# A four-layer image network on one core: the scan stage's 3x3 convolution as nine shifted matmuls, residual additions by identity matmuls, background work at other units

### What is the reference?

```python
# t: (64, 784, 96) tokens; DI = 192, N = 16 states, RANK = 6, K = 4 directions
xz = layernorm(t, norm1_g, norm1_b) @ in_proj_w.T + in_proj_b
xi, z = split(xz, 2)                                  # 192 channels each
xi = silu(conv3x3_depthwise(xi, conv_w, padding=1) + conv_b)
xs = [xi by rows, xi by columns, both reversed]
dt, Bs, Cs = projections of xs                        # dt through softplus
h_t = h_(t-1) * exp(dt_t * A) + dt_t * B_t * x_t      # for 784 t, 16 states, 4 directions
y = sum_n h_t * C_t + Ds * xs                         # directions put back in order and summed
t = t + (layernorm(y) * out_norm_g + out_norm_b) * silu(z) @ out_proj_w.T + out_proj_b
t = t + gelu(layernorm(t, norm2) @ mlp_w1.T + mlp_b1) @ mlp_w2.T + mlp_b2
```

### Which lines change?

The input projection of the 192 convolved channels and the depthwise convolution become one set of nine matmuls per output: weight `wf[:, k, :]` is the projection times tap k of the convolution, and the moving operand is a shifted window of the normalised input, which VectorE's layer norm writes into the inside of a zero-bordered image `xp`. Row 97 of `xp` holds ones inside and zeros in the border and carries the projection's bias. ScalarE then adds the convolution's bias while it moves the result out of PSUM. The two residual additions become an identity matmul at the head of the accumulation. The scale and shift of the output norm go from VectorE to ScalarE. The ring of C rows has six buffers instead of eight. Nearly all background steps have new unit numbers. `cen` has its own tile, where it shared one with the padded image; the init builds `wf`.

```diff
-RC = 8
+RC = 6
@@ scan_init_dve
+            e.memset(xp[:, :, :, :], 0.0).then_inc(S["b_vec"], 1)
+            e.memset(xp[96:97, :, 1:HW + 1, 1:HW + 1], 1.0).then_inc(S["b_vec"], 1)
+            tt(e, wf[0:96, :, 0:128], wf[0:96, :, 0:128], ip[:, 0, :].unsqueeze(1).broadcast_to([96, 9, 128]), ALU.mult).then_inc(S["b_vec"], 1)
...
@@ before_pool
-            e.memset(tD[:, 0:2700], 0.0).then_inc(S["p_pool"], 1)
@@ before_pe
-            for q in range(2):
-                for T in range(3):
...
+            for T in range(3):
+                for k in range(9):
+                    if k == 0:
+                        e.wait_ge(S["p_vec"], 4)
+                        claim(e, S["p_act"], 7 + T)
+                    for u in range(2):
+                        for s in (T,) if T < 2 else (0, 1):
+                            o = PS[:, 6 + u, 0:HALF] if T < 2 else PS[64 * s:64 * s + 64, 6 + u, 0:HALF]
+                            ins = mm(e, grid(o), wf[:, k, 0:128] if T < 2 else wf[:, k, 128:DI],
+                                     xp[:, s, k // 3 + 14 * u:k // 3 + 14 * u + 14, k % 3:k % 3 + HW], k == 0, k == 8)
+                    if k == 8:
+                        ins.then_inc(S["p_mm"], 1)
                     yield
+            for T in range(3):
+                claim(e, S["p_act"], 10 + T)
+                for u in range(2):
+                    for s in (T,) if T < 2 else (0, 1):
+                        o = PS[:, 6 + u, 0:HALF] if T < 2 else PS[64 * s:64 * s + 64, 6 + u, 0:HALF]
+                        ins = mm(e, grid(o), ip[:, 2, :] if T < 2 else ip[:, 3, 64 * s:64 * s + 64], inner(s, u), True, True)
+                ins.then_inc(S["p_mm"], 1)
+                yield
@@ before_dve
-            for k in range(9):
-                dy, dx = divmod(k, 3)
-                for T in range(3):
...
-                    if k == 0:
-                        ins = ts(e, a3, win, wcol, ALU.mult, cb[:, T // 2:T // 2 + 1], ALU.add)
-                    else:
-                        ins = stt(e, a3, win, wcol, a3, ALU.mult, ALU.add)
@@ behind_dve
-                ts(e, cen[:, T, :], cen[:, T, :], og[:, 0, T // 2:T // 2 + 1], ALU.mult,
-                   og[:, 1, T // 2:T // 2 + 1], ALU.add).then_inc(S["q_vec"], 1)
...
-                tt(e, xo, xo, lo_, ALU.add).then_inc(S["q_vec"], 1)
@@ behind_act
+                e.activation(cen[:, T, :], cen[:, T, :], ACT.Identity, bias=og[:, 1, T // 2:T // 2 + 1],
+                             scale=og[:, 0, T // 2:T // 2 + 1]).then_inc(S["q_act"], 1)
@@ behind_pe
-                over192(e, s, 6, op[:, 0, :], op[:, 1, :], 96, slot_of(cen), 0)
...
+                for u in range(2):
+                    o = PS[0:96, 6 + u, 0:HALF]
+                    mm(e, o, ident[0:96, 0:96], x2[:, s * L + u * HALF:s * L + (u + 1) * HALF], True, False)
+                    mm(e, o, op[:, 0, :], cen[:, s, u * HALF:(u + 1) * HALF], False, False)
+                    ins = mm(e, o, op[64 * s:64 * s + 64, 1, :], cen[64 * s:64 * s + 64, 2, u * HALF:(u + 1) * HALF], False, True)
@@ places
-            pe=dict(steps0=[7], steps1=[21], steps2=[35], ... steps6=[101], ... heads1=[1, 3, 9],
-                 behind=[13, 15, 17, 19, 23, 26, 31, ... 91, 93, 96, 98],
-                 before=[105, 109, 111, 116, 119, 121, 123, 126, 128, 132], heads0=[175, 177, 180]),
+            pe=dict(steps0=[2], steps1=[18], steps2=[34], ... steps6=[98], ... heads1=[4, 6, 8],
+                 behind=[15, 16, 20, 21, 23, 24, 28, ... 85, 87, 90, 92],
+                 before=[100, 104, 106, 110, 116, 117, 118, 119, 120, 121, 123, 124, 125, 132, 133, 134, 135, 136, 137, 139, 140, 141, 148, 149, 150, 151, 153, 154, 155, 156, 158, 160, 164, 166],
+                 heads0=[177, 179, 181]),
-            dve=dict(..., behind=[2, 3, 5, 8, 10, 12, 17, ... 70, 75, 96, 101],
-                 before=[107, 112, 113, 119, 121, 123, 126, ... 164, 166], heads0=[180]),
+            dve=dict(..., heads1=[8], behind=[5, 6, 10, 11, 13, 15, 18, 23, 26, 32, 35, 40, 58, 63, 64, 71],
+                 before=[102, 107, 108, 113], heads0=[181]),
```

More of the change, by code:

```diff
@@ L167, in norm_pe, with norm_dve @@
                 yield
-        def norm_dve(e, src, xc, sq, dst, b0, nb, sm, m0, sv, v0, sa, a0):
+        def norm_dve(e, src, xc, sq, dst, b0, nb, sm, m0, sv, v0, sa, a0, form=lambda a: a):
             for s in range(2):
@@ L174, in norm_dve @@
                 e.wait_ge(S[sa], a0 + 3 * s + 3)
-                tt(e, dst[s], xc[s], sq[s], ALU.mult).then_inc(S[sv], 1)
+                tt(e, dst[s], form(xc[s]), form(sq[s]), ALU.mult).then_inc(S[sv], 1)
                 yield
@@ L614, in build @@
             ip = sb("ip", [96, 4, 128]); n1 = sb("n1", [96, 2]); ipb0 = sb("ipb0", [128, 4]); ipb = sb("ipb", [128, 4])
-            cw = sb("cw", [128, 2, 9]); cb = sb("cb", [128, 2])
+            cb = sb("cb", [128, 2]); brow = sb("brow", [97, DI])
+            wf = sb("wf", [97, 9, DI]); xp = sb("xp", [97, 2, HW + 2, HW + 2])
             wx = sb("wx", [128, 2, 3, MX]); wd = sb("wd", [56, 2, 6, 128])
@@ L632, in build @@
             tA = sb("tA", [128, 2, 3, L]); tB_ = sb("tB", [128, 3, L]); tC_ = sb("tC", [128, 3, L])
-            tD = sb("tD", [128, 3 * L + 384])
+            cen = sb("cen", [128, 3, L])
+            n97 = cen[0:96, 0, 0:97]
         used_b0 = signals("b_cst b_exp b_vec b_mm")
         def scan_init_sp(e):
-            for dst, src in ((ip[:, :, :], d["ip"]), (n1[:, :], d["n1"]), (ipb0[:, :], d["ipb"]), (cw[:, :, :], d["cw"]),
-                             (cb[:, :], d["cb"]), (ds_[:, :, :], d["Ds"]), (og[:, :, :], d["og"]), (j192[:, :], d["k_j192"]),
+            for dst, src in ((ip[:, :, :], d["ip"]), (n1[:, :], d["n1"]), (ipb0[:, :], d["ipb"]), (brow[96:97, :], d["ipr"]),
+                             (wf[:, :, :], d["cwr"].partition_broadcast(97)), (cb[:, :], d["cb"]), (ds_[:, :, :], d["Ds"]), (og[:, :, :], d["og"]), (j192[:, :], d["k_j192"]),
                              (op[:, :, :], d["op"]), (opb[:, :], d["opb"]), (n2[:, :], d["n2"]), (m1[:, :], d["m1"]),
@@ L644, in scan_init_sp @@
                 e.dma_start(dst, src).then_inc(S["b_cst"], 16)
-            e.wait_ge(S["b_cst"], 320)
+            e.wait_ge(S["b_cst"], 336)
             fence_sp(e, used_b0)
         def scan_init_act(e):
-            e.wait_ge(S["b_cst"], 320)
+            e.wait_ge(S["b_cst"], 336)
             e.activation(Ab[:, :, 0:4 * NS], Ab[:, :, 0:4 * NS], ACT.Exp).then_inc(S["b_exp"], 1)
@@ L654, in scan_init_dve @@
             e.memset(less[:, :], -1.0).then_inc(S["b_vec"], 1)
+            e.memset(n97[:, :], 0.0).then_inc(S["b_vec"], 1)
+            e.memset(xp[:, :, :, :], 0.0).then_inc(S["b_vec"], 1)
+            e.wait_ge(S["b_vec"], 3)
+            e.memset(xp[96:97, :, 1:HW + 1, 1:HW + 1], 1.0).then_inc(S["b_vec"], 1)
+            e.wait_ge(S["b_cst"], 336)
+            e.tensor_copy(n97[:, 96:97], n1[:, 1:2]).then_inc(S["b_vec"], 1)
             e.wait_ge(S["b_exp"], 1)
@@ L659, in scan_init_dve @@
             tt(e, m1b[:, :], m1b0[:, :], PS[:, 1, 256:259], ALU.add).then_inc(S["b_vec"], 1)
+            e.wait_ge(S["b_mm"], 2)
+            tt(e, brow[96:97, :], brow[96:97, :], PS[96:97, 2, 0:DI], ALU.add).then_inc(S["b_vec"], 1)
             ts(e, ip[:, :, :], ip[:, :, :], n1[:, 0:1], ALU.mult).then_inc(S["b_vec"], 1)
             ts(e, m1[:, :], m1[:, :], n2[:, 0:1], ALU.mult).then_inc(S["b_vec"], 1)
+            e.wait_ge(S["b_vec"], 10)
+            tt(e, wf[0:96, :, 0:128], wf[0:96, :, 0:128], ip[:, 0, :].unsqueeze(1).broadcast_to([96, 9, 128]), ALU.mult).then_inc(S["b_vec"], 1)
+            tt(e, wf[0:96, :, 128:DI], wf[0:96, :, 128:DI], ip[:, 1, 0:64].unsqueeze(1).broadcast_to([96, 9, 64]), ALU.mult).then_inc(S["b_vec"], 1)
+            tt(e, wf[96:97, :, :], wf[96:97, :, :], brow[96:97, :].unsqueeze(1).broadcast_to([1, 9, DI]), ALU.mult).then_inc(S["b_vec"], 1)
             e.tensor_copy(one[:, :, :], oneF.rearrange("p (s n) -> p s n", s=2)).then_inc(S["b_vec"], 1)
@@ L664, in scan_init_dve @@
             tt(e, dsum[:, :], ds_[:, 0, :], ds_[:, 1, :], ALU.add).then_inc(S["b_vec"], 1)
-            e.wait_ge(S["b_vec"], 9)
+            e.wait_ge(S["b_vec"], 17)
             tt(e, dsum[:, :], dsum[:, :], ds_[:, 2, :], ALU.add).then_inc(S["b_vec"], 1)
-            e.wait_ge(S["b_vec"], 10)
+            e.wait_ge(S["b_vec"], 18)
             tt(e, dsum[:, :], dsum[:, :], ds_[:, 3, :], ALU.add).then_inc(S["b_vec"], 1)
@@ L677, in scan_init_pe @@
             ins.then_inc(S["b_mm"], 1)
+            e.wait_ge(S["b_vec"], 5)
+            mm(e, PS[0:97, 2, 0:128], n97[:, :], ip[:, 0, :], True, True)
+            mm(e, PS[0:97, 2, 128:DI], n97[:, :], ip[:, 1, 0:64], True, True).then_inc(S["b_mm"], 1)
             fence(e, "pe")
@@ L691, in claim, with grid, inner @@
             holder[:] = release, upto
-        xpad = tD[:, 0:2700].rearrange("p (t h w) -> p t h w", t=3, h=30)
         names_p = "p_x p_mm p_vec p_act p_pool p_xs0 p_xs1 p_sz"
+        def grid(a):
```

(106 more changed lines are left out.)

### Where does the old version spend its time?

How to read it: one execution, slowest core, us unless ns; L and a number is a source line. 1 busy time by engine, 2 the same in 40 slices (tenths; PEclk the granted TensorE clock), 3 DMA queues, 4 the chain that set the end, 5 groups by cost and what they waited for, 6 DMA issues and landing times. The chain is left out here.

```text
span 31722.7 us, 233192 instructions
## 1 busy us (share of the span) xinstructions
PE 22880.4 (72%) x71762; PEld 11140.2 (35%) x71762; DVE 25986.1 (82%) x23720; ACT 14185.4 (45%) x17943; POOL 20651.8 (65%) x11109
## 2 busy tenths in 40 slices
PE   7888886777667766777777776777777766666666
PEld 3444442333333333333333333333333334443443
DVE  7888887999989998999989998999989955554555
ACT  5666663444444444444444444444444423332333
POOL 5767666777777777777777777777777733332332
PEclk9999998999999999999999999999999977776777
DMA  1000004444444444444444444444444411111111
GB/s 37 12 13 12 13 12 137 141 142 142 146 146 142 144 140 153 141 143 142 147 147 142 144 141 153 141 142 141 146 147 142 144 56 34 34 33 31 34 34 32
DMA packets 1138519, 3271.21 MB, mean 103 GB/s; under 512 B 165588, under 2 KB 179764, under 8 KB 1100624
## 3 DMA queue, kind: packets, MB, share of 16 engines
q1 hardware_dynamic: 1137488, 3259.16, 32.9%
HBM read 2918.13 MB, written 321.13 MB: 102 GB/s over the span
## 5 line engine op out<-in xcount | busy, mean ns | idle before, releaser
L54 POOL TENSOR_TENSOR b_hC<-b_hh,b_Cb 128x784 f32<-128x784 f32 x6144 | 12352.8, 2014 | 5111.2 <-DVE b_hh L1172 4938.6
L1172 DVE TENSOR_TENSOR_SCAN b_hh<-b_dA,PS 128x784 f32<-128x784 f32 x6144 | 10979.7, 1787 | 841.3 <-ACT b_dA L1148 24.6
L50 PE MATMUL PS<-b_hC,ident 128*128 128x512 f32 (+1 forms) x24576 | 9797.6, 523 | 649.9 <-POOL b_hC L54 632.2
L1148 ACT ACTIVATE b_dA<-b_dt,b_Ab 128x784 f32<-128x784 f32 x6144 | 5782.8, 946 | 8784.3 <-DVE b_hh L1172 7875.6
L54 DVE TENSOR_TENSOR PS<-b_dtx,PS 128x784 f32<-128x784 f32 x6144 | 5907.6, 962 | 836.0 <-PE PS L50 540.5
L50 PEld LDWEIGHTS PS<-b_hC,ident 128*128 128x128 f32 x24576 | 4448.8, 200 | 4885.5 <-issue 3363.5
L50 PE MATMUL PS<-b_stk,b_one 96*128 96x512 bf16 (+1 forms) x8192 | 2211.4, 355 | 3868.6 <-DVE b_hh L1172 3600.4
L54 POOL TENSOR_TENSOR a_side_acc<-a_side_acc,a_side_tmp 128x784 f32<-128x784 f32 x1728 | 3233.4, 1876 | 1370.7 <-ACT a_side_tmp L465 1164.1
L64 DVE SCALAR_TENSOR_TENSOR PS<-a_pad,a_ker,PS 128x784 f32<-128x784 f32 x3328 | 3459.5, 1040 | 158.9 <-PE PS L50 38.6
L50 PE MATMUL PS<-a_pad,a_dg 128*128 128x392 f32 x7424 | 2643.8, 513 | 245.8 <-ACT a_o L473 104.4
L50 PEld LDWEIGHTS PS<-b_stk,b_one 96*128 96x128 bf16 x8192 | 537.5, 101 | 5815.1 <-DVE b_hh L1172 5274.2
(11 more groups left out here) (221 smaller groups left out, 28678.6 us busy)
## 6 DMA issues: line engine op xcount, KB each, us to landing
b_Cb<-c_scratch SPq DMA_DIRECT2D x4096, 392.0 KB, 3.4
b_Cb<-c_scratch SPq DMA_DIRECT2D x4096, 196.0 KB, 3.4
x<-out SPq DMA_DIRECT2D x128, 588.0 KB, 4.9
xs_scratch<-b_tA SPq DMA_DIRECT2D x64, 1176.0 KB, 5.6
b_xv<-xs_scratch SPq DMA_DIRECT2D x64, 1176.0 KB, 10.4
y_scratch<-b_yb SPq DMA_DIRECT2D x192, 392.0 KB, 4.5
b_tA<-y_scratch SPq DMA_DIRECT2D x64, 1176.0 KB, 16.8
sz_scratch<-b_tC SPq DMA_DIRECT2D x32, 1176.0 KB, 8.1
```

Source lines behind the costliest of these rows:

```text
L50: return e.matmul(out, lhsT, rhs, start=start, stop=stop, skip_group_check=True)
L54: return e.tensor_tensor(out=out, in0=a, in1=b, op=op)
L1148: e.activation(dA[g % 3][:, :], dtb[g // 16 % 2][:, :], ACT.Exp, scale=Ab[:, o, c_:c_ + 1]).then_inc(S["s_dA"], 1)
L1172: e.tensor_tensor_scan(out=h, data0=a, data1=x, initial=0.0, op0=ALU.mult, op1=ALU.add).then_inc(S["s_scan"], 1)
```

### What were the times without the change?

| what | value |
|---|---|
| time, median of 3 runs | 32049.63 us (31749.18 to 32063.49) |
| profiled execution | 31724.55 us, span 31722.7 us |
| VectorE busy | 25986.1 us, 82% of the span |
| TensorE matmul busy | 22880.4 us, 72% |
| GpSimd busy | 20651.8 us, 65% |
| ScalarE busy | 14185.4 us, 45% |
| mean granted TensorE clock | 0.896 |
| scans of the scan stage | 6144, 1787 ns each, from 4901.0 to 25556.2 us |
| GpSimd's products with C | 6144, 2014 ns each |

### What was expected?

VectorE was taken to set the scan stage's pace; 39.5 + 8 + 6 - 8 = 45.5 us a pair, times 31 pairs, 1410 us: 32,050 - 1410 = 30,640 us. Range 30,150 to 31,200 us.

### Did it help?

Run time went down by 5.4%.

| | before | after |
|---|---|---|
| time, median of 4 runs | 31899.4 us (31742.88 to 32063.49) | 30176.03 us (30140.93 to 30186.84) |
| profiled execution | 31724.55 us | 30178.42 us |
| VectorE busy, scan stage (20,500 and 18,850 us of it) | 18451.23 us, 90% | 17105.13 us, 91% |
| TensorE matmul busy, same stretches | 14528.09 us, 71% | 15051.22 us, 80% |
| granted TensorE clock, same stretches | 0.94 | 0.96 |

The ratio is 0.9457, with a 95% interval of 0.9392 to 0.9523: 5.4% faster. The kernel before isn't equally long in all its executions: 13 runs on two occasions lay between 31,734 and 31,755 or between 32,044 and 32,071 us, eight on a third between 31,977 and 32,029 us, and the profile of before is of a short one. The median before, 31,899 us, lies between the two lengths: the change saves 5.8% of 32,050 us and 4.9% of 31,745 us.

A forecast was written before the change was run, and what follows sets the result against it.

The forecast's parts named there:

- VectorE's taps and additions: Scan stage: 27 convolution taps (33.0 us) and four residual additions (6.5 us) leave VectorE, 39.5 us a pair, all on the path.
- The merge's wait: Merge of the two scan directions waits 13.7 us a pair for its load; starting three units later gives back 8 us.
- the wait for the first decay products: VectorE waits 9.3 us a pair there; moving the first step's work five units ahead should give back about 6 us.
- The taps' cost on TensorE: A TensorE unit with a tap needs 3.0 to 3.1 us against 2.79; over 27 units, 8 us a pair lost.
- the three terms for waits: Per pair: 8 us gained at the merge, 6 at the first decay products, 8 lost to taps on TensorE.
- The two halves of a tap overlap: TensorE, tile of halves: matmuls into different output columns overlap, so a tap there was counted the same as a full one.
- The strongest rival: TensorE: half-width matmuls don't overlap and clock halves during taps; 84 us a pair lost, about 33,000 us; slower by over 1%: 0.04.
- The shorter ring for the rows of C: Six buffers instead of eight for C, counted as nothing, with doubt about the start of each pair.

### Why the forecast of 30,640 us was 464 us above the measured time, and which of its terms were off

The measured 30,176 us lies at the lower edge of the stated range of 30,150 to 31,200 us. The forecast took 1410 us, 4.4%, off a time before of 32,050 us; measured against the same 32,050 us it was 1874 us, a third more. Against the median before of 31,899 us it was 5.4%.

**Main cause.** VectorE sets the pace of the scan stage, so work taken from it between the units shortens every pair by its whole time. Per pair VectorE's background (what it runs between a scan and the next besides the unit's own product) fell from 75.3 us (83.4 us in a longer execution of the kernel before) to 30.7 us, and the pair from 648.7 (657.4) to 597.3 us. With 24 of the 27 convolution taps left out of the old kernel and nothing else changed, it took 31,085 instead of 32,053 us. A pair was 28.9 us shorter than in the longer execution, against which the whole change brings 60.0 us: about half of the gain, by itself. The residual additions and the output norm's scale and shift weren't tried alone; their part is read from the background.

**VectorE's taps and additions were counted as 39.5 us a pair: right in kind, too small.** This term has most of the error. The background fell by 44.6 us against the shorter execution. The output norm's scale and shift weren't in the sum (40.0 us over 15.4 pairs, 2.6 us), and the first taps of 1.6 us were counted at 1.22. In the longer execution of 31,992 us those instructions are longer still, 1.36 us a tap and 2.0 us an addition, and against it the background fell by 52.7 us. Neither mean is the work of a tap: 589 of the 744 taps in the loop of the shorter execution take 1.01 us, and all 155 that start while GpSimd runs a product or sum take 1.60 to 4.28 us. The base of the sum, 32,050 us, and the trace from which its terms were read, of 31,724 us, were of different executions; that was not noticed.

**The merge's wait (8 us) and the wait for the first decay products (6 us).** The merge's wait for its load fell by 10.4 us (13.3 to 2.9), and the wait that the earlier first step was to end, 6.2 us, went. With the early places alone put into the old kernel, the waits of VectorE fell by 13.3 us a pair, and the time was 31,632 instead of 32,053 us. But in the whole change a new wait of 5.4 us came at the second-order heads, the steps that make B, C and dt for the second scan order, and the forecast didn't have it. Smaller waits changed both ways, the largest a new one of 2.3 us behind unit 48, where TensorE does the output projection. All waits together fell by 7.4 us only.

**The taps' cost on TensorE, 8 us given back, was mis-sized: 2.4 us.** That a tap unit needs 2.98 us of TensorE was right. That VectorE waits for the difference in every such unit was wrong. The broadcast row of B is made up to two units ahead and the taps come in runs of up to six with units between them, so TensorE falls behind by 0.2 us a unit and catches up again, and VectorE waits for it only 1.5 us a pair, behind three of the runs. With eight of nine taps left out, a pair was only 2.4 us shorter and the kernel took 30,081 us. That the three terms for waits came near in sum, 8 + 6 - 8 = 6 us against 7.4, is luck: what the taps didn't cost made up for the heads' wait of 5.4 us.

**The two halves of a tap overlap, as was assumed.** In the tile that holds 64 rows of each image a tap is two matmuls of half the width. The strongest rival, at about 33,000 us, needed that they don't overlap, and half the clock as well. With both halves written to the same columns, which leaves out the second image's rows of that tile, a tap took 2.85 instead of 1.54 us and the kernel 30,484 us, 308 more; the granted clock of the stage was 0.96 of full speed after, and 0.94 before. The Trainium skill, "TensorE: Matmul & The Clock Gate", Part 3, says that matmuls with few output columns run at the same time when each has its own group of columns; the 1.54 against 2.85 us agree.

**The shorter ring for the rows of C, six buffers instead of eight, counted as nothing with a doubt about the start of each pair.** The traces speak for the doubt. Timeline of the changed kernel at the start of a pair:

```profile
11504.12 1.61 DVE L54 TENSOR_TENSOR b_tA<-b_tA 128x784 f32<-128x784 f32 x1 [3.82 <-DMA b_tA<-y_scratch]
...
11510.82 5.46 POOL L54 TENSOR_TENSOR b_hC<-b_hh,b_Cb 128x784 f32<-128x784 f32 x3 [11.35 <-DMA b_Cb<-c_scratch]
...
11512.71 2.98 PE L50 MATMUL PS<-b_hC,ident 128*128 128x512 f32 x4 [3.28 <-POOL b_hC L54]
...
11515.48 2.56 PE L50 MATMUL PS<-b_xv,b_wx 128*128 128x392 f32 x6
...
11518.08 0.82 ACT L967 ACTIVATE b_part<-PS 64x784 bf16<-64x784 f32 x1 [8.56 <-PE PS L50]
...
11519.77 0.97 DVE L54 TENSOR_TENSOR b_rows<-PS,b_part 64x784 f32<-64x784 f32 x1 [4.71 <-ACT b_rows L969]
```

With six buffers the first five rows of C are asked for ahead of the large loads of the merge, and the sixth comes behind them. GpSimd waits 11.35 us for it, TensorE's sum waits for GpSimd, and the matmul of the heads stands in line behind the sum; ScalarE waits for that matmul and VectorE for ScalarE: that is the new wait at the heads. With the ring of eight and nearly the same places in the old kernel it was 1.2 instead of 5.4 us, and GpSimd waited for rows of C 43.2 us from 10,000 to 20,000 us instead of 166.1. This was read from the traces; the ring alone wasn't tried, so that it is the cause isn't shown.

**Outside the loop** the change loses about 64 us, which the forecast left out: the first scan starts 48 us later (4949.3 against 4901.0 us), and the stretch behind the last scan is 16 us longer. At the start, constants arrive 28 us later and the first convolution, with nothing beside it, takes 40 us on TensorE.

### What carries over to other kernels?

Find the engine that sets the pace and count the background work that stands between its steps: that work is worth its full time, and the same work on an engine with idle time ahead of a buffer costs nearly nothing, if it comes in short runs with pauses to catch up (here 2.4 us a pair for 24 taps). Read the terms of a forecast and its base from the same execution, and look at the shortest record of an instruction beside the mean of its group: the mean can hold waits for another engine. Places of background work are worth tuning by the waits that they make, since a load or a sum that comes a few units late shows as one wait per pair.

### What did the runs show of the hardware that wasn't expected?

In these traces VectorE's instructions that read only SBUF wait for GpSimd's products and sums, or hold them up. The layer norm's multiply in the changed kernel, timeline of VectorE and GpSimd behind unit 107:

```profile
11817.24 1.85 POOL L54 TENSOR_TENSOR b_dt<-b_dt,b_eb 128x784 f32<-128x784 f32 x1
...
11819.04 1.85 POOL L54 TENSOR_TENSOR b_hC<-b_hh,b_Cb 128x784 f32<-128x784 f32 x1
11819.16 6.15 DVE L54 TENSOR_TENSOR b_xp<-xn,lnt 96x784 f32<-96x784 f32 x1
...
11820.85 1.84 POOL L54 TENSOR_TENSOR b_dtx<-b_dt,b_xv 128x784 f32<-128x784 f32 x1
...
11822.64 1.84 POOL L54 TENSOR_TENSOR b_hC<-b_hh,b_Cb 128x784 f32<-128x784 f32 x1
11825.23 0.96 DVE L54 TENSOR_TENSOR PS<-b_dtx,PS 128x784 f32<-128x784 f32 x1
```

It is issued at 11819.16, while GpSimd runs, and ends at 11825.31: 0.83 us behind the end of GpSimd's third instruction in a row (11824.48). Where it starts with GpSimd idle the same multiply takes 0.95 us. With two of GpSimd's sums made short it took 4.1 us here in the mean. It also goes the other way round; the kernel before, with GpSimd's product issued 0.16 us behind a tap:

```profile
11781.67 1.01 DVE L64 SCALAR_TENSOR_TENSOR b_tB<-b_tD,b_cw,b_tB 128x784 f32<-128x784 f32 x1
11781.83 2.58 POOL L54 TENSOR_TENSOR b_hC<-b_hh,b_Cb 128x784 f32<-128x784 f32 x1 [0.93 <-DVE b_hh L1172]
```

GpSimd's product takes 2.58 us instead of 1.86. VectorE's instructions with one operand in PSUM keep their length beside a busy GpSimd: the subtraction of the mean takes 0.94 us everywhere, and the scan 1.785 to 1.791 us. The Trainium skill, "SBUF — State Buffer", section "Who interferes with whom", says that a VectorE instruction with two SBUF inputs contends with a GpSimd instruction that reads SBUF, that their shared port pair is an exclusive lock, and that issue order decides who blocks. The rows agree that the two exclude each other. On the order they show something else: the multiply, issued at 11819.16, was passed by two GpSimd instructions that were issued behind it, at 11820.85 and 11822.64.
